# Attention with small heads and a routed feed-forward: six PSUM banks for scores, small outputs in the other two, and a new order within the second scores

## The diff under test

1. `bank_table`: six banks for A and B, two for the others. The pools become one at the second scores of item 57, the first late one, instead of at the first feed-forward tile.
2. For items before 57 two small outputs share a bank with another (`JOINED`, `joined`): `tO` of an item goes into columns 256 to 383 of the bank that holds PV of the next item, and `wo` of an item into the same columns of the bank with tz of the next. Such a bank comes free when the second reader (`oTs`, `x1`) is done. So that no engine reads the bank while PE writes it, `us` now also waits for `tO` of the item before, and `norm` for `wo` of the item before.
3. In B the four bf16 maxima matmuls come first, each behind the wait for its bank, and then the four products, which signal `m_B`. The wait for the group's maxima (`v_nT`) moves ahead of all of it.

```diff
--- before.py
+++ after.py
@@ -281,25 +281,43 @@
            "rank": ("place", 1), "up": ("gelu", 1), "down": ("ye", 1), "t_xT": ("t_xs", 1), "yT": ("yo", 1), "sum": ("fin", 1), "bo": ("bo", 1), "vis": ("vis", 1)}
 
 
+JOINED = {"wo": "tz", "tO": "PV"}
+
+
+def joined(stage, n, i):
+
+    t = GB * n + i + 1
+    return (JOINED[stage], t // GB, t % GB) if stage in JOINED and t < min(LATE_BATCH) else None
+
+
+def has_joined(n, i):
+
+    return 0 < GB * n + i < min(LATE_BATCH)
+
+
 def bank_table(order):
 
 
 
-    scores, others, table = [(i, None) for i in range(5)], [(i, None) for i in range(5, 8)], {}
+    scores, others, table = [(i, None) for i in range(6)], [(i, None) for i in range(6, 8)], {}
     freed_by = {v: k for k, (v, _) in EMPTIES.items()}
-    tiles = False
+    one = False
 
     def pool(stage):
-        return scores if tiles or stage in ("A", "B") else others
+        return scores if one or stage in ("A", "B") else others
 
     for stage, n, i in order:
-        if stage == "up" and not tiles:
-            tiles = True
+        if stage == "B" and GB * n + i == min(LATE_BATCH):
+            one = True
             scores += others
-        if stage in EMPTIES and not (stage == "down" and i):
+        if joined(stage, n, i):
+            table[stage, n, i] = table[joined(stage, n, i)]
+        elif stage in EMPTIES and not (stage == "down" and i):
             table[stage, n, i] = [pool(stage).pop(0) for _ in range(EMPTIES[stage][1])]
         if stage in freed_by:
             by_half = stage in ("max", "exp")
+            if stage in ("norm", "us") and has_joined(n, i):
+                continue
             had = (freed_by[stage], n, i // 2 if by_half else i)
             for g, (b, _) in enumerate(table.get(had, [])):
                 if not by_half or g // 2 == i % 2:
@@ -734,13 +752,16 @@
                 elif stage == "us":
                     t = GB * n + i
                     e.wait_ge(m_PV, t + 1)
+                    if has_joined(n, i):
+                        e.wait_ge(m_tO, t)
                     e.wait_ge(m_tz, max(t - 1, 0))
                     e.activation(u_[t % 2][:, :, :].rearrange("p h q -> p (h q)"), banks[bank_of["PV", n, i][0][0]][:, 0:256], ACT.Identity,
                                  bias=con[:, C_EPS:C_EPS + 1]).then_inc(a_U, 1)
                 elif stage == "oTs":
 
                     t = GB * n + i
-                    bk = banks[bank_of["tO", n, i][0][0]]
+                    at = 256 if joined("tO", n, i) else 0
+                    bk = banks[bank_of["tO", n, i][0][0]][:, at:at + 128]
                     e.wait_ge(m_tO, t + 1)
                     e.wait_ge(a_oT, t)
                     e.activation(oc[:, :], bk[:, 127:128], ACT.Identity, scale=pt_[:, 0:1]).then_inc(a_oc, 1)
@@ -894,6 +915,8 @@
                 elif stage == "norm":
                     z = banks[bank_of["tz", n, i][0][0]][:, 0:256].rearrange("q (g c) -> q g c", g=4)[:, :, 0:4 * HW].rearrange("q g (j d) -> q g j d", d=HW)
                     e.wait_ge(m_tz, t + 1)
+                    if has_joined(n, i):
+                        e.wait_ge(m_wo, t)
                     e.wait_ge(v_on, t)
                     e.reciprocal(rc[:, :, :], z[:, :, :, 8]).then_inc(v_rc, 1)
                     e.wait_ge(v_rc, t + 1)
@@ -901,7 +924,8 @@
                     e.tensor_tensor(on_[t % 2][:, :, :, :], z[:, :, :, 0:8], rc[:, :, :].unsqueeze(3).to_broadcast([128, 4, 4, 8]),
                                     ALU.mult).then_inc(v_on, 1)
                 elif stage == "x1":
-                    bk = banks[bank_of["wo", n, i][0][0]]
+                    at = 256 if joined("wo", n, i) else 0
+                    bk = banks[bank_of["wo", n, i][0][0]][:, at:at + 128]
                     xb = x_[n % NX]
                     e.wait_ge(m_wo, t + 1)
                     e.wait_ge(p_xb, n + 1)
@@ -1338,16 +1362,16 @@
                 elif stage == "B":
                     e.wait_ge(d_qb[n % 2], 64 * (n // 2 + 1))
                     e.wait_ge(a_K, n + 1)
+                    e.wait_ge(v_nT, n + 1)
                     taken = bank_of[stage, n, i]
                     for g, (b, had) in enumerate(taken):
                         emptied(had)
+                        e.matmul(banks[b][0:LK, :], selb[32 * g:32 * g + 32, i, :],
+                                 nmT_[n % 2][32 * g:32 * g + 32, :, :].rearrange("p j q -> p (j q)"), start=True, stop=False,
+                                 skip_group_check=True)
+                    for g, (b, _) in enumerate(taken):
                         e.matmul(banks[b][0:LK, :], kT_[n % 3][32 * g:32 * g + 32, LK * i:LK * i + LK],
-                                 qblk_[n % 2][32 * g:32 * g + 32, i, :, :].rearrange("p j q -> p (j q)"), start=True, stop=False,
-                                 skip_group_check=True)
-                    e.wait_ge(v_nT, n + 1)
-                    for g, (b, _) in enumerate(taken):
-                        e.matmul(banks[b][0:LK, :], selb[32 * g:32 * g + 32, i, :],
-                                 nmT_[n % 2][32 * g:32 * g + 32, :, :].rearrange("p j q -> p (j q)"), start=False, stop=True,
+                                 qblk_[n % 2][32 * g:32 * g + 32, i, :, :].rearrange("p j q -> p (j q)"), start=False, stop=True,
                                  skip_group_check=True).then_inc(m_B, 1)
                 elif stage == "PV":
                     bk = take(stage, n, i)
@@ -1370,13 +1394,13 @@
                     e.transpose(z[:, :, 0:32], u_[t % 2][:, 0, :], ident)
                     e.transpose(z[:, :, 3 * HW:3 * HW + 32], u_[t % 2][:, 1, :], ident).then_inc(m_tz, 1)
                 elif stage == "tO":
-                    bk = take(stage, n, i)
+                    bk = banks[bank_of[stage, n, i][0][0]][:, 256:384] if joined(stage, n, i) else take(stage, n, i)[:, 0:128]
                     e.wait_ge(v_on, t + 1)
-                    e.transpose(bk[:, 0:128], on_[t % 2][:, :, :, :].rearrange("q g j d -> q (g j d)"), ident).then_inc(m_tO, 1)
+                    e.transpose(bk, on_[t % 2][:, :, :, :].rearrange("q g j d -> q (g j d)"), ident).then_inc(m_tO, 1)
                 elif stage == "wo":
-                    bk = take(stage, n, i)
+                    bk = banks[bank_of[stage, n, i][0][0]][:, 256:384] if joined(stage, n, i) else take(stage, n, i)[:, 0:128]
                     e.wait_ge(a_oT, t + 1)
-                    e.matmul(bk[:, 0:128], oT_[t % 2][:, :], wo[:, :], start=True, stop=True).then_inc(m_wo, 1)
+                    e.matmul(bk, oT_[t % 2][:, :], wo[:, :], start=True, stop=True, skip_group_check=True).then_inc(m_wo, 1)
                 elif stage == "x2T":
                     bk = take(stage, n, i)
                     p = PORTION_OF[n]

```

## The program it belongs to

```
x = x + attention(layernorm(x), ctx, ctx)      # 16 heads of width 8
x = x + ffn(layernorm(x))

def attention(q_input, k_input, v_input, ...):
    Q, K, V = q_input @ wq.T + bq, k_input @ wk.T + bk, v_input @ wv.T + bv
    scores = einsum('bhqd,bhkd->bhqk', Qh, Kh) / sqrt(8)
    scores = where(causal | key_padding, -inf, scores)
    return (softmax(scores) @ Vh, heads joined) @ wo.T + bo

def ffn(x):                                    # 8 experts, 2 per token, and a shared one
    w = top-2 of sigmoid(x @ gate_w + bias), normalised
    out = shared(x) * 0.1 + sum_e w[e] * expert_e(x) * 0.1
    return out / (max|out| + 1e-6)
```

## Where the time went without the edit

| | us |
|---|---|
| timed runs, median of 3 | 857.86 (857.03 to 858.45) |
| span of the profiled execution | 887.9 |
| PE busy in it | 792.5 (89%) |
| DVE busy | 635.1 (72%) |
| ACT busy | 638.0 (72%) |
| POOL busy | 539.8 (61%) |

### Profiler output for the unedited kernel

The page is one execution under the profiler, slowest core; times in us unless marked ns, Lnnn a source line. Parts: engine busy times, 40 slices in busy tenths (PEclk is TensorE's granted clock), DMA queues, the critical chain, the costliest instruction groups (busy, mean ns, idle before and its releaser), DMA issues.

```text
span 887.9 us, 21709 instructions
## 1 busy us (share of the span) xinstructions
PE 792.5 (89%) x6977; PEld 536.7 (60%) x6977; DVE 635.1 (72%) x1774; ACT 638.0 (72%) x1185; POOL 539.8 (61%) x634
## 2 busy tenths in 40 slices
PE   5799999989999999999885747999999999967994
PEld 2355555545555555555454536888888888866773
DVE  5756667778687777856664547787777778756897
ACT  3478887877877777876596636988888888858730
POOL 6456665787878788776465743056666565644531
PEclk9899999999999999999898867999999999989998
DMA  4542643352222222211001113667777788773983
GB/s 123 163 141 86 201 127 112 108 164 60 68 72 74 65 74 82 68 59 49 29 20 58 46 69 110 240 218 257 249 246 262 248 293 288 269 227 108 249 232 106
DMA packets 100934, 126.97 MB, mean 143 GB/s; under 512 B 20919, under 2 KB 82039, under 8 KB 94807
## 3 DMA queue, kind: packets, MB, share of 16 engines
q1 hardware_dynamic: 92183, 107.08, 38.3%
q0 software_dynamic: 8640, 18.50, 5.9%
HBM read 77.84 MB, written 39.64 MB: 132 GB/s over the span
## 4 chain that ended last, share of the span: by engine, by line
PE 66%; DVE 9%; ACT 8%; issue 7%; another core or an unknown queue 4%; POOL 3%; SPq 1%; DMA 1%; ACTq 0%; DVEq 0%; POOLq 0%
PE bank L1344 8%; PE bank L1329 6%; ACT prob L760 5%; PE bank L1426 5%; PE bank L1424 5%; PE bank L1435 5%; PE bank L1437 5%; PE bank L1436 5%; PE bank L1425 5%; PE bank L1349 3%; PE bank L1361 3%; PE bank L1322 3%; PE bank L1443 2%; PE bank L1411 2%
## 5 line engine op out<-in xcount | busy, mean ns | idle before, releaser
L760 ACT ACTIVATE prob<-bank,padb,sc 120x512 f32<-120x512 f32 x256 | 178.1, 776 | 80.5 <-PE bank L1349 64.6
L1210 POOL DMA_INDIRECT y_scratch<-yo,ti x142 | 141.1, 993 | 131.2 <-DVE yo L1111 99.2
L1188 POOL TENSOR_SCALAR_AFFINE_SELECT prob<-prob 120x512 f32<-120x512 f32 x256 | 161.7, 635 | 86.2 <-ACT prob L760 80.6
L832 DVE TENSOR_REDUCE nm<-bank 128x4 f32<-128x480 f32 x256 | 150.2, 648 | 66.9 <-PE bank L1329 66.9
L1088 DVE TENSOR_TENSOR gl<-gf,gh 128x512 fp32r<-128x512 f32 (+1 forms) x220 | 144.3, 659 | 59.9 <-ACT gh L808 55.7
L1203 POOL DMA_INDIRECT xs_scratch<-x2r,idx x128 | 127.2, 993 | 49.9 <-issue 33.0
L808 ACT ACTIVATE gh<-gf 128x512 fp32r<-128x512 f32 (+1 forms) x220 | 132.5, 602 | 5.1
L1344 PE MATMUL bank<-qblk,kT 32*120 32x512 f32 x512 | 118.0, 650 | 0.1
L802 ACT ACTIVATE gf<-bank,wt 128x512 f32<-128x512 f32 (+1 forms) x156 | 99.7, 639 | 10.0 <-remote 5.6
L802 ACT ACTIVATE gf<-bank,shb 128x512 f32<-128x512 f32 x64 | 43.5, 679 | 47.0 <-DVE gl L1088 15.9
L1329 PE MATMUL bank<-kblk,qT 32*128 32x480 f32 x512 | 70.5, 616 | 0.7 <-DMA kblk<-kT 0.7
(11 more groups left out here) (202 smaller groups left out, 1653.3 us busy)
## 6 DMA issues: line engine op xcount, KB each, us to landing
wt<-w_scratch SPq DMA_DIRECT2D x39, 1032.0 KB
xt<-xs_scratch SPq DMA_DIRECT2D x32, 280.0 KB
w_scratch<-x2t SPq DMA_DIRECT2D x8, 1024.0 KB
wt<-y_scratch SPq DMA_DIRECT2D x28, 256.0 KB, 4.8
xs_scratch<-padc SPq DMA_DIRECT2D x15, 280.0 KB, 2.9
x<-in_x SPq DMA_DIRECT2D x16, 256.0 KB, 3.0
qblk<-qT SPq DMA_DIRECT2D x64, 64.0 KB
x_scratch<-x SPq DMA_DIRECT2D x16, 256.0 KB, 2.4
```

What stands on the lines that cost most here:

```text
L760: e.activation(prob[u % NP][0:LK, :], banks[bi][0:LK, :], ACT.Exp, scale=sc[0:LK, 0:1], bias=padb[0:LK, t:t + 1]).then_inc(a_ex, 1)
L832: e.tensor_reduce(nm[:, g, i // 2, :], bk[:, 0:480].rearrange("p (j k) -> p j k", j=4), AX.X, ALU.max, negate=True).then_inc(v_mx, 1)
L1188: e.affine_select(out=pv, in_=pv, compare_op=ALU.is_ge, fill=0.0, base=0, pattern=[[0, 4], [1, 128]], channel_multiplier=-1).then_inc(p_cu ...
L1210: e.indirect_dma_start(y_dram, bass.IndirectOffsetOnAxis(ap=ti_[r % NWS][:, c:c + 1], axis=0), yo_[r % NYO][:, c, :], None).then_inc(d_y[r ...
```

## Measured

The kernel now needs 0.67% less time.

| | before | after |
|---|---|---|
| timed runs, median of 6 and 6 | 857.67 (856.43 to 858.45) | 851.01 (850.15 to 855.68) |
| ratio, 95% interval | | 0.9933 [0.9911, 0.9956] |
| profiled execution, span | 887.9, 854.4 in one taken later | 848.5 |

The change gains 6.7 us, a third of the 20 forecast. The sign was right, and the time lies in the range; the size was not. The 30 us by which the first profiled execution stood above the timed runs were that execution's own: a second one of the same kernel has a span of 854.4 and the same slots, and lacks idle time between 470 and 540 us, behind the attention stage.

A forecast was written before the change was run, and what follows sets the result against it. PE was taken as held up by banks awaiting DVE's maxima and ACT's exponentials. Slots of 6.72 + 6.23 + 6.4 + 5.76 make groups 25.1 instead of 25.95; over the stage 20 us off 857.86 gives 838, range 818 to 853.

The forecast's parts named there:

- the slots 2, 3 and 4: Slots run between second-scores starts in a group of four items; these were put at 6.23, 6.4 and 5.76 us.
- part 3: Chain from second scores through ACT's exponentials, oT and output product: no slot under 5.76 us; slot 4 gains 0.2.
- part 1: Second scores, maxima before products: block 1.28 us, saving PE 0.37 to 0.85 per block, up to 1.9 in routing groups.
- parts 2 and 5: Six score banks save 0 to 0.8 us per first-scores block; waits of `u` for `tO`, `norm` for `wo` cost nothing.
- the slower rival: PV in slots 2 and 3 waits for `x1` behind DVE's maxima; kernel 10 us slower, 868; chance 0.08.
- part 6: POOL's scatters and bias addition: slot 3 can't fall below 6.4 us while scatters run.
- slot 1: First slot of a group, where `q` waits for oT: 6.72 us instead of 6.89.
- Part 7: DVE in routing groups: 7.5 us from maxima to maxima without a real gap; gain 0.9 us, as in other groups.
- next 12 groups: Groups from 88 us to 412: gains of 2.7 and 8.4 us, plus 2 for longer groups; 13.1 together.
- last 7 slots: The last items, where the pools join earlier: 3 us gained, estimated from four blocks at 0.8.
- Little gain: Rival: second scores wait for maxima, first scores for exponentials, at DVE's and ACT's pace; gain 7 us, 851; chance 0.17.
- parts 3 and 4: Part 3, plus waits from two small-output banks: slot 1 6.72 instead of 6.89, slot 2 6.23 instead of 6.37.

The follow-up runs named there:

- the select held back: The changed kernel, with POOL's select of a group's fourth item held back until DVE has finished `nm` of the next group: 840.45 us, ratio 0.9793.
- the best kernel: The changed kernel with the select held back, plus eleven extra matmuls on PE before x2T of group 13: 835.29 us, ratio 0.975.

## Review

### Why the prediction was right and wrong

**Right: the block, the slots 2, 3 and 4, and what they rest on.** The block was put at 1.28 and took 1.22; the first exponential comes 1.32 after its start (1.37). Slots 4 and 2 last 5.76 and 6.24, against 5.76 and 6.23. In slot 4 the chain through ACT (part 3) is the one seen: `tz` waits 0.29 for oT at 313.60. In slot 2 the idle time on PE is another, of which the prediction has nothing: `k` waits 0.30 for x2Ts to empty its bank (at 300.65). But oT ends at 301.61 and `tz` starts at 301.66 behind `k`, so both paths end together, and the forecast holds by either. That the slots don't gain what their blocks give up was the point of that part. The rule that matmuls end in program order, on which the order's price rested, has nothing against it here: put alone into the old kernel, the order costs nothing.

**A size off: part 1.** The order brings nothing without the banks and 0.05 us per slot with them. Part 1 credited it with 0.47 per block on PE; the new banks alone give nearly all of that, since with six the old order hardly waits.

**Right: parts 2 and 5, and the slower rival's refutal.** Masks wait for exponentials no more, `u` and `norm` cost nothing, PV waits for `x1` 0.3 us in 250. Slot 3 came out at PE's 6.18, not at POOL's 6.4: part 6 took POOL's work as the bound of each slot, but the bias addition comes once in a group, and POOL catches up in a longer slot.

**Wrong: slot 1.** Without routing it was taken at 6.72 and measured 7.97 at full clock and 9.45 to 9.59 where the clock fell; with routing it came to 7.84 and, where the clock fell, to 8.70 and 8.72. Three things in the prediction failed together. Part 7 said that "the maxima also stand ahead of nmT, for which PE waits already"; it took this wait as given, and didn't ask what else stands between maxima and `nm` on DVE. `nb` stands there, which waits for POOL's root. Part 6 looked at POOL only as a pace for slots, and not at which of its operations come to lie beside DVE's. And nothing in the sum had a term for the granted clock, which was 1.00 from 50 to 400 us before. The price by row: in the slot at 314.19 the idle time before `nmT` is 2.32, the half clock behind it adds 0.9 to the products and 0.6 to `q`, less the 1.1 that `q` would have waited for oT anyway: 2.7, against 9.59 - 6.76 = 2.8. In the slot at 261.17 only the idle time less the 1.1 is left, 1.2, and 7.97 - 6.76 is 1.2 too. Over the twelve groups slot 1 takes 102.4 us, and 87.4 with the select held back: 15.0 of the 15.4 by which the forecast missed them. The timed runs show the lower clock as well: 0.958 to 0.970 in the six of the changed kernel, 0.966 to 0.977 in eight of the kernel before. Once either the place of `nm` or the select is changed, slot 1 is 6.76, and the forecast's terms come true, here with the select held back and then also with the extra matmuls:

| part | forecast | after | select held | and PE kept busy |
|---|---|---|---|---|
| 8 slots, to about 88 | -4 | -3.6 | -4.4 | -3.6 |
| next 12 groups | -13.1 | +2.3 | -12.4 | -11.4 |
| last 7 slots | -3 | -1.4 | +0.5 | -3.5 |

**Wrong by place: the last items.** The 3 us were an estimate from four blocks. At the same granted clock, 0.92 over these slots in both profiles, 1.4 us came. The 3.5 with PE kept busy came at 1.00, and no profile of the kernel before ran there at 1.00, so how much of them the banks give is not shown. The waits of PE ahead of the half clock are waits for ACT and DVE, which the banks don't touch.

**Rivals.** "Little gain" gave 851, the time that was measured, and by another mechanism: it had second scores wait for maxima and first scores for exponentials, and these waits are 1.6 us over four and none. So the rule of the Trainium skill, TensorEngine Tiling (Array Packing), "PSUM Bottleneck", which that rival stood on, is not what took the missing gain. Where it does bear is slots 2 and 4, which end with ACT's copies out of PSUM, and the forecast had that in parts 3 and 4. The right number of that rival was chance.

**Open.** Slot 1 of routing groups still lasts 7.84 in the best kernel, since the maxima stand behind a routing stage; two ways to move it failed. What decides whether the clock falls after 2.3 us of idle time is not shown, and what it costs among the regular groups is seen in slots of a profile, not in a median.

### What to carry to other kernels

When a change makes one engine faster, follow what its results trigger on the engines off the critical path: here POOL's select followed its root at once, instead of 0.3 us later, and landed on three small DVE operations that stood on PE's path. In front of every small operation on such a path ask what its engine's order puts ahead of it; here a shift of one place in that order was worth more than the whole change. And an idle stretch of PE like the 2.3 us here can cost more than its length: read the durations of the matmuls behind it.

### What the hardware showed unexpectedly

- A 128x4 DVE operation of 0.16 us took 1.18 us beside POOL's select. Operations with two inputs in SBUF and the cast were slowed; maxima from PSUM (648 and 649 ns before and after) and reductions weren't. The three small operations end at 317.92, 318.55 and 319.17, each right behind one of the select's four instructions of 0.6 us (317.90, 318.49 and 319.08).
- After 2.32 us of idle time PE ran at 1.2 GHz instead of 2.4 for a while: 1.93 us for products of 1.03. After the same idle time in another group it did not, and twice it did after waits of 0.50 and 0.36. In the last items 46.0, 41.0 and 37.1 us were taken for the same attention work at granted clocks of 0.74, 0.88 and 1.00.
- Superfluous matmuls in an idle stretch of PE, 2.55 us of them, took the median from 840.45 to 835.29, by the ratios 3.7 us; 2.7 of it are seen in the profile.
